# The inverse of each head's softmax sums, taken by GpSimd as a power in place of VectorE's reciprocals, in self and cross attention

**Profile.** One profiled execution on the slowest core, in us unless ns is written; L12 is line 12 of the kernel. 1 busy time (PEld: TensorE's weight loads), 2 busy tenths in 40 slices (PEclk: granted clock), 3 DMA queues, 4 the chain that ended last, 5 costly groups with the idle time before them and its releaser, 6 DMA issues. The chain is left out here.

```text
span 1782.2 us, 37123 instructions
## 1 busy us (share of the span) xinstructions
PE 1518.5 (85%) x11072; PEld 1280.8 (72%) x11072; DVE 1319.2 (74%) x4152; ACT 1059.0 (59%) x3201; POOL 692.2 (39%) x643
## 2 busy tenths in 40 slices
PE   3699899978978888886399999999579998889986
PEld 3577777766767777774389999999467777667764
DVE  4788888878778887884766666665367887888786
ACT  3566666656656665673533333333268777878784
POOL 2444444434434443443100000000246665656574
PEclk9799999988989999998699999999689999999999
DMA  6322222342323332320600000000422222222220
GB/s 205 116 68 73 65 71 71 87 144 67 85 82 82 90 89 73 89 72 8 199 1 1 1 0 0 0 0 1 122 73 64 76 57 74 75 63 64 79 58 24
DMA packets 120205, 118.87 MB, mean 67 GB/s; under 512 B 25824, under 2 KB 100448, under 8 KB 120032
## 3 DMA queue, kind: packets, MB, share of 16 engines
q1 hardware_dynamic: 119264, 115.25, 23.4%
q0 software_dynamic: 768, 1.57, 0.3%
HBM read 40.19 MB, written 4.19 MB: 25 GB/s over the span
## 5 line engine op out<-in xcount | busy, mean ns | idle before, releaser
L502 POOL TENSOR_TENSOR prob<-prob,inv 128x512 f32<-128x512 f32 x256 | 286.0, 1117 | 428.4 <-DVE inv L841 428.4
L564 ACT ACTIVATE prob<-prob,neg_max 128x256 f32<-128x256 f32 x512 | 256.0, 503 | 164.2 <-DVE neg_max L858 163.9
L1275 POOL TENSOR_TENSOR gqa_prob<-gqa_prob,gqa_inv 128x512 f32<-128x512 f32 x256 | 272.1, 1074 | 203.7 <-DVE gqa_inv L1648 203.0
L1330 ACT ACTIVATE gqa_prob<-gqa_prob,gqa_neg_max 128x256 f32<-128x256 f32 x512 | 254.7, 501 | 57.6 <-DVE gqa_neg_max L1657 57.3
L858 DVE CUSTOM_DVE_ANT_0 prob<-prob,offset 128x256 f32<-128x256 f32 x512 | 225.1, 476 | 49.7 <-DVE prob L849 49.7
L1657 DVE CUSTOM_DVE_ANT_0 gqa_prob<-bank,gqa_masks 128x256 f32<-128x256 f32 x512 | 194.2, 415 | 32.8 <-PE bank L1426 32.5
L557 ACT ACTIVATE prob_t<-bank 128x512 f32<-128x512 f32 x256 | 150.1, 586 | 79.8 <-PE bank L663 79.3
L849 DVE TENSOR_TENSOR prob<-bank,masks 128x512 f32<-128x512 f32 x256 | 173.8, 679 | 18.4 <-PE bank L653 12.2
L1851 ACT ACTIVATE mlp_ring<-bank,mlp_b_col 128x256 f32<-128x256 f32 x128 | 61.0, 476 | 209.8 <-DVE mlp_hid_lo L1942 120.0
L92 PE MATMUL bank<-xt_hi,w_hi 128*128 128x256 f32 x512 | 153.3, 299 | 34.9 <-DVE xt_lo L814 31.9
L663 PE MATMUL bank<-ident,prob 128*128 128x128 f32 x1024 | 164.6, 286 | 16.1 <-POOL prob L502 15.7
(11 more groups left out here) (143 smaller groups left out, 4159.2 us busy)
## 6 DMA issues: line engine op xcount, KB each, us to landing
k_stack<-part_hi SPq DMA_DIRECT2D x256, 64.0 KB, 2.0
q_stack<-part_hi SPq DMA_DIRECT2D x240, 64.0 KB, 2.0
k_stack<-part_lo SPq DMA_DIRECT2D x128, 64.0 KB, 2.0
mlp_ring<-in_L_xattn_w SPq DMA_DIRECT2D x32, 256.0 KB, 3.9
gqa_q_stack<-gqa_part_hi SPq DMA_DIRECT2D x128, 64.0 KB, 2.0
q_stack<-part_lo SPq DMA_DIRECT2D x120, 64.0 KB, 2.0
x<-in_x SPq DMA_DIRECT2D x8, 512.0 KB, 7.5
xn<-in_ctx SPq DMA_DIRECT2D x16, 256.0 KB, 3.0
```

Of the source, the lines that this page charges most:

```text
L502: nc.gpsimd.tensor_tensor(pr, pr, inv[:, u % PROBS, :].rearrange("p (t a) -> p t a", a=1) .broadcast_to([P, TOK, TOKENS]), ALU.mult).then_ ...
L564: ins = nc.scalar.activation(pr, pr, ACT.Exp, bias=neg_max[:, u % PROBS, h:h + 1], scale=-1.0, accum_out=sums[:, u % PROBS, h:h + 1])
L1275: nc.gpsimd.tensor_tensor(pr, pr, inv[:, u % PROBS, :].rearrange("p (t a) -> p t a", a=1) .broadcast_to([P, TOK, TOKENS]), ALU.mult).then_ ...
L1330: ins = nc.scalar.activation(pr, pr, ACT.Exp, bias=neg_max[:, u % PROBS, h:h + 1], scale=-1.0, accum_out=sums[:, u % PROBS, h:h + 1])
```

**Old kernel.**

| | before |
|---|---|
| time, median of 3 runs | 1784.6 us (1782.48 to 1784.75) |
| the profiled execution's own time | 1784.04 us |
| its span in the trace | 1782.2 us |
| granted TensorE clock, mean | 0.93 |
| self and cross attention, first to last multiplication by the inverse | 47.0 to 824.6 us |
| 100 to 800 us: busy TensorE, VectorE, ScalarE, GpSimd | 615.6, 574.4, 454.3, 306.9 us of 700 |
| reciprocals L841 (VectorE) | 256 x 159 ns (median) |
| multiplications L502 (GpSimd) | 256 x 1117 ns (mean), 1042 (median), 1547 (longest) |
| additions of the offset with maxima L858 (VectorE) | 512 x 476 ns (mean), 424 (median), 1510 (longest) |
| masking L849 (VectorE) | 256 x 679 ns (mean), 660 to 693 |

**Computes.**

```python
def attention(q, k, v, mask):                      # 16 heads of 32, 256 x 256 scores
    scores = jnp.einsum('bhqd,bhkd->bhqk', q, k) / jnp.sqrt(jnp.float32(HD))
    scores = scores * mask - 10000.0 * (1.0 - mask)
    probs = jax.nn.softmax(scores, axis=-1)        # the division by the sums is meant here
    return jnp.einsum('bhqk,bhkd->bhqd', probs, v)

ln_out = layernorm(hidden_states, ln1_s, ln1_b)
q, k, v = jnp.split(ln_out @ w_qkv + b_qkv, 3, axis=-1)
x = hidden_states + merge_heads(attention(split_heads(q), split_heads(k), split_heads(v), ltor_mask)) @ w_ao + b_ao
ln_out = layernorm(x, ln2_s, ln2_b)
q = ln_out @ w_q + b_q
k, v = jnp.split(encoder_states @ w_kv + b_kv, 2, axis=-1)
x = x + merge_heads(attention(split_heads(q), split_heads(k), split_heads(v), cross_mask)) @ w_co + b_co
```

**Modification.** GpSimd fills a 128 x 2 tile with -1 once. For each head it waits for the exponentials, raises the 128 x 2 sums to the power -1, waits for that to be written, and multiplies the probabilities as before. VectorE's reciprocals are gone, and VectorE no longer waits for the exponentials. The grouped attention behind the MLP keeps its own.

```diff
@@ gpsimd
         nc.gpsimd.memset(exponent[:, :], -0.5).then_inc(s.exponent_in, 1)
+        nc.gpsimd.memset(minus[:, :], -1.0).then_inc(s.minus_one, 1)
         pool.wait_ge(s.exponent_in, 1)
+        pool.wait_ge(s.minus_one, 1)
@@ gpsimd, step
                 for u, ub in unit_at(t, SUM_LAG, b, attend, finish):
+                    passed(pool, s.exp_done, nth(ub, NU, u + 1), s.pool_passed)
+                    nc.gpsimd.tensor_tensor(inv[:, u % PROBS, :], sums[:, u % PROBS, :], minus[:, :],
+                                            ALU.pow).then_inc(s.inv_done, 1)
                     pool.wait_ge(s.inv_done, nth(ub, NU, u + 1))
                     pr = prob[:, u % PROBS, :, :]
                     nc.gpsimd.tensor_tensor(pr, pr, inv[:, u % PROBS, :].rearrange("p (t a) -> p t a", a=1)
@@ vector
-        def reciprocals(u, b):
-            dve.wait_ge(s.exp_done, nth(b, NU, u + 1))
-            nc.vector.reciprocal(inv[:, u % PROBS, :], sums[:, u % PROBS, :]).then_inc(s.inv_done, 1)
-
@@ vector, step
                     apply_mask(t, b)
                     maxima(t, b)
-                for u, ub in unit_at(t, SUM_LAG, b, attend, finish):
-                    reciprocals(u, ub)
                 if project and attend and t < TOK:
                     normalise(t, after(b))
```

More of the change, by code:

```diff
@@ L222, in attention_layers @@
     v_bias, o_bias, n_scale, n_bias = mem["v_bias"], mem["o_bias"], mem["n_scale"], mem["n_bias"]
+    minus = mem["minus"]
     neg_max, sums, inv, q_bias, k_bias = mem["neg_max"], mem["sums"], mem["inv"], mem["q_bias"], mem["k_bias"]
@@ L264, in attention_layers @@
         centred normed mask_loaded offset_in
-        proj_done high_done proj_free scores_done masked maxed exp_done inv_done prob_done
+        proj_done high_done proj_free scores_done masked maxed exp_done inv_done prob_done minus_one
         turned pt_even pt_odd pv_done ctx_high ctx_split out_done x_biased out_added stats_done
@@ L2041, in layers_memory @@
                          ("stats", [P, TOK, 6], F32), ("first_stats", [P, TILES, 6], F32),
-                         ("moments", [P, TILES, 2], F32), ("var", [P, TILES], F32), ("exponent", [P, TILES], F32)):
+                         ("minus", [P, TOK], F32), ("moments", [P, TILES, 2], F32), ("var", [P, TILES], F32), ("exponent", [P, TILES], F32)):
         mem[n] = place(n, shape, dt)
```

**Effect.** New time over old: 1.0163, so slower.

| | before | after |
|---|---|---|
| time, median | 1783.5 us (4 runs) | 1810.7 us (4 runs, 1809.1 to 1815.6) |
| ratio to before, 95% interval | | 1.0163 (1.014 to 1.0186) |
| the profiled execution's own time | 1784.0 us | 1810.2 us |
| last multiplication by the inverse starts at | 823.6 us | 848.4 us |
| VectorE busy, whole span | 1319.2 us | 1349.9 us |

The change makes the kernel 27 us slower. The end of self and cross attention moves by 24.8 us (848.4 - 823.6), nearly all of the 26.0 us by which the span grew. VectorE, from which 256 operations were taken, is busy for 30.7 us more.

A forecast was written before the change was run, and what follows sets the result against it. TensorE (88% busy) and VectorE (82%) were taken to bound each other in self and cross attention. 1784.6 - 10 (reciprocals) + 24 (collisions), with nothing for the power, gave about 1798 us, range 1768 to 1835 us.

The forecast's parts named there:

- 10 us saved by the reciprocals: VectorE, self and cross attention: removing 256 reciprocals frees about 20 us, half of it expected at the end, -10 us.
- nothing for the power on GpSimd: GpSimd: power of 0.71 us a head plus multiplication, about 1.8 of a 3.05 us slot, fits; latency costs nothing.
- 24 us lost to collisions: Multiplication no longer behind VectorE's L858 additions: about 38 us more on VectorE, partly absorbed, +24 us at the end.
- the time that VectorE loses by more collisions: VectorE: 76 us of new collisions, less today's that fall away, leaves about 38 us more.
- all collisions of the kernel before: VectorE: today's collisions, 512 x 0.05 us on L858 and some 12 us on normalisation, were to fall away.
- 76 forecast: VectorE after the change: multiplications starting at a random phase cost it 0.3 us a head, 76 us in all.
- The estimate of how often they collide: A multiplication starting within 1.04 us before an L858 pair or in its first collides: 1.39 of 3.05 us at random.
- The rival that fell: Multiplication mostly falls behind the L858 pair or beside bank-reading operations; only the 20 us remain, about 1772 us; faster 0.31.

**Why the prediction was wrong in size.**

The prediction was a slowdown of 13 us, to 1798 us, from three terms: 10 us saved by the reciprocals that leave VectorE, nothing for the power on GpSimd, and 24 us lost to collisions of the multiplication with VectorE. Measured were 1810.7 us against 1783.5, 27 us more. The direction and the mechanism of the collisions were right; the size was half of what came. The steps that failed are the 10 us for the reciprocals (measured: 1 us), the zero for the power (9 us, where the multiplication is held behind the maxima) and the time that VectorE loses by more collisions (53 us, not 38).

**Main cause: the multiplication lost its place behind VectorE's maxima.** The reciprocal did more than compute: in VectorE's order it stood behind the two 128x256 additions with maxima, which read both inputs from SBUF, and it released GpSimd's multiplication of 1.04 us there. Released by the exponentials instead, the multiplication often runs into these additions, and an addition beside it takes up to 1.31 us in place of 0.42. The additions' mean rose from 476 to 585 ns with the median unchanged. With nothing but a wait for those maxima put in front of the multiplication, the changed kernel fell from 1810.7 to 1791.2 us, 19.5 us; without the power, where the multiplication starts still earlier, the same wait was worth 35.2 us (1817.4 to 1782.2). So the lost place is most of the 27 us.

**The step that failed most: the term for the saved reciprocals.** The prediction gave 10 us of the 20 us freed on VectorE to the end. A kernel with neither reciprocals nor power, the multiplication released by the maxima, took 1782.2 us, 0.9998 of the kernel before (0.9982 to 1.0013, which is -3 to +2 us), although its VectorE is busy for 12.8 us less (1306.4 against 1319.2). With a power on GpSimd in both, the kernel with and the one without reciprocals differ by 0.3 us. So the freed 20 us were worth nothing that can be told from zero, in an engine that is busy for 82% of the stage. Some 4 us of them went into the additions, whose mean was 483 ns in place of 476; where the rest is lost wasn't traced. Of the 13 us between 14 forecast (24 - 10) and 27 measured this term makes 9.

**The rest: power and collisions together, forecast at 24 us and measured at 28.5** (1782.2 to 1810.7). How these divide depends on which comes first. With the multiplication held behind the maxima the power adds 9.0 us, and its release then 19.5. With the multiplication released first, that costs 35.2 us, and the power then costs nothing that shows (1817.4 us without it, 1810.7 with it; the intervals of the ratios, 1.0167 to 1.0218 and 1.014 to 1.0186, overlap). Each way adds up to 27.5 us with the reciprocals' -1.0, but only because the kernels are taken one after the other; the sum is no check. The 19.5 us lie near the forecast's 24 in part by luck, as the next steps show.

**The term for the power was wrong.** The prediction set it to zero, since power and multiplication fill 1.8 of 3.05 us in a slot and the probabilities are used two slots later. That is the mean slot. With the power added for nothing the kernel before went to 1791.5 us, 8.3 us more (1.0053, 1.0035 to 1.0071), and the kernel with the wait is 9.0 us slower with the power than without. The trace shows a backlog in the one slot in sixteen in which GpSimd adds the output bias for 2.9 us: with a multiplication that makes 3.9 us, with the power 4.7. GpSimd falls further behind, and for some slots its multiplications start late, on top of VectorE's additions and up to 1.2 us after TensorE wanted them. Such waits stand in six batches of self attention and add up to 6.1 us; cross attention has none over 0.5 us up to its last batch. That this backlog makes up the whole 8 to 9 us is argued from the trace, not shown: no kernel was run with the bias additions moved.

**The collisions were more than forecast.** The prediction let all collisions of the kernel before, 38 us, fall away. They measured 37 us (512 x 52 ns on the additions, 32 x 338 ns on the second step of the normalisation), but 18 of them are lost by additions beside the output bias, and there 22 us are lost after the change too. After the change 90 us are held up (512 x 160 ns, and 32 x 236 ns on the first step of the normalisation), against 76 forecast. The normalisation before and after:

```profile
L788 DVE SCALAR_TENSOR_TENSOR xn<-xn,rstd,n_bias x32: 729/744/1534, 12.7 to 745.9; 128x512 f32<-128x512 f32 x32
L788 DVE SCALAR_TENSOR_TENSOR xn<-xn,rstd,n_bias 128x512 f32<-128x512 f32 x32 | 34.5, 1082 | 0.0
L786 DVE SCALAR_TENSOR_TENSOR xn<-x,mean,n_scale x32: 737/747/1614, 11.5 to 763.6; 128x512 f32<-128x512 f32 x32
L786 DVE SCALAR_TENSOR_TENSOR xn<-x,mean,n_scale 128x512 f32<-128x512 f32 x32 | 31.4, 983 | 1.0 <-POOL rstd L471 1.0
```

So VectorE loses 53 us more by collisions, not 38; with the 20 us of the reciprocals that is about +33 us against the +18 us implied, and its busy time rose by 30.7 us. How much of a collision reaches the end was forecast well: 24 of 38, or 0.63. Taking the wait away held VectorE up for 36 us more with the power and 55 without (additions and normalisation), and 19.5 and 35.2 us of these reached the end, 0.54 and 0.63.

The estimate of how often they collide held roughly: a start unrelated to VectorE was to collide in 1.39 of 3.05 us, 117 of 256 times; by starts the trace has 132. Without the power it has 155, so the start is not at random: the exponentials that release it themselves follow VectorE's maxima.

**The rival that fell.** The forecast's way to the other side was that the multiplication would mostly miss the additions and leave the time at 1772 us. It missed them 124 of 256 times, somewhat less often than a start at random would (139).

**What to carry to other kernels.**

A small operation in an engine's order can be the thing that keeps two engines apart. Before it is moved to another engine, ask what its completion releases, and what the released instruction will then run beside; if it must move, keep its place with a wait (here one wait was worth 19.5 to 35 us). When work is added to an engine that seems to have room, look at its fullest slot, not at the mean one. And time freed on an engine that shares the limit with another can be worth nothing, as the 20 us here were: a kernel with the work left out shows what it is worth.

**What the runs showed of the hardware.**

- VectorE and GpSimd stop each other by instruction: a 128x256 VectorE addition with both inputs in SBUF took up to 1.31 us instead of 0.42 beside one 128x512 GpSimd multiplication on SBUF, and up to 1.51 us beside the bias additions. The first addition of a pair, when it started up to 0.85 us behind a multiplication of the usual 1.04 us, ended 1.31 to 1.33 us after the multiplication's start in all 49 cases before and 51 after. VectorE's 128x512 masking with one input in a bank stayed at 669 to 694 ns in all 256 instances, and the 128x256 maxima of the second attention, which read a bank and a mask, stayed at 393 to 426 ns in all 512, of which over half ran beside GpSimd's 128x512 multiplications.
- The power on GpSimd, 128x2 values from SBUF, takes 0.70 us and didn't stop VectorE in any of 114 overlaps with such an addition (0.41 to 0.46 us), though one started 0.11 us after it. The Trainium skill, page "SBUF — State Buffer", section "SBUF: two separate sides", says that whichever of the two starts first has the shared ports for the whole instruction; for this short power the measurement differs, since VectorE's additions ran freely over much of its span. The power itself took over 0.8 us in 76 of 256 instances, 1.06 us at most, in 75 of them beside a VectorE operation with two inputs in SBUF.
- Less work with a worse start is slower: no power, no reciprocals, but the earliest multiplications gave the longest time of all, 1817.4 us.
